# A graph network kernel: four changes of order around sparse attention (last group, late loads, mixed groups, first mask)

**Profiler page.** One profiled execution on the slowest core, in us unless ns is written; L12 is line 12 of the kernel. 1 busy time (PEld: TensorE's weight loads), 2 busy tenths in 40 slices (PEclk: granted clock), 3 DMA queues, 4 the chain that ended last, 5 costly groups with the idle time before them and its releaser, 6 DMA issues.

```text
span 1428.8 us, 19158 instructions
## 1 busy us (share of the span) xinstructions
PE 1246.0 (87%) x4768; PEld 679.2 (48%) x4768; DVE 1002.4 (70%) x1649; ACT 694.9 (49%) x2322; POOL 653.7 (46%) x717
## 2 busy tenths in 40 slices
PE   3599666665587999999999999799999999998997
PEld 2445222221232666776776776444444444443443
DVE  7525799996789999999999999577220154124067
ACT  2204466664464999999999999522100100110010
POOL 5777777777042788888888887000000000000030
PEclk7799799998788999999999999999999999999999
DMA  9813011111032899999999999700101002000001
GB/s 324 252 64 108 7 13 13 10 8 8 7 134 71 302 341 336 348 334 345 343 352 333 358 341 328 259 30 0 59 12 48 0 0 74 0 0 0 0 15 45
DMA packets 116473, 200.93 MB, mean 141 GB/s; under 512 B 53536, under 2 KB 62496, under 8 KB 116128
## 3 DMA queue, kind: packets, MB, share of 16 engines
q0 software_dynamic: 47360, 145.06, 28.6%
q1 hardware_dynamic: 69024, 54.84, 13.5%
HBM read 184.44 MB, written 15.41 MB: 140 GB/s over the span
## 4 chain that ended last, share of the span: by engine, by line
PE 60%; POOL 17%; issue 9%; DVE 8%; DMA 3%; ACT 2%; DVEq 1%; SPq 0%; ACTq 0%; POOLq 0%
POOL records L509 17%; PE ps L1490 13%; PE ps L1560 12%; PE ps L1464 10%; PE ps L1535 4%; PE ps L1575 4%; PE ps L1573 4%; PE ps L1549 4%; DVE score L1028 2%; PE ps L1524 2%; PE ps L1587 2%; PE ps L1585 2%; DMA records<-PV,row_i 2%; PE ps L1441 1%; ACT PV L686 1%
## 5 line engine op out<-in xcount | busy, mean ns | idle before, releaser
L509 POOL DMA_INDIRECT records<-PV,row_i x256 | 265.7, 1038 | 91.4 <-issue 89.6
L569 POOL TENSOR_TENSOR Xw<-Xw,VECw 128x512 f32<-128x512 f32 x8 | 11.4, 1456 | 481.4 <-PE ps L1575 481.4
L1464 PE MATMUL ps<-W,ohT 128*128 x816 | 190.0, 383 | 8.4 <-DVE PR L1023 5.7
L1560 PE MATMUL ps<-CT,Xw 128*128 128x512 f32 x384 | 168.4, 601 | 2.3 <-DVE Xw L901 2.3
L530 POOL DMA_INDIRECT KV<-kv_table,dst_i x136 | 132.7, 976 | 75.4 <-PE ps L1444 38.5
L1028 DVE TENSOR_REDUCE score<-PR 128x32 f32<-128x2048 f32 x68 | 154.7, 2274 | 0.0
L583 ACT ACTIVATE std<-var_e 128x1 f32<-128x1 f32 (+2 forms) x35 | 7.1, 204 | 249.4 <-DVE var_e L879 249.4
L1407 PE MATMUL ps<-PR,oh_b 128*128 128x512 bf16 x272 | 72.2, 412 | 57.9 <-DVE PR L986 30.1
L1464 PEld LDWEIGHTS ps<-W,ohT 128*128 128x128 bf16 x816 | 77.8, 98 | 90.3 <-issue 13.6
L1560 PEld LDWEIGHTS ps<-CT,Xw 128*128 128x128 f32 x384 | 74.0, 193 | 95.8 <-issue 92.5
L644 ACT ACTIVATE TR<-iota_c,recs 128x128 bf16<-128x128 int16 x272 | 87.3, 390 | 43.3 <-DMA recs<-records 34.6
(11 more groups left out here) (273 smaller groups left out, 2337.7 us busy)
## 6 DMA issues: line engine op xcount, KB each, us to landing
inv_degree<-codes SPq DMA_DIRECT2D x68, 128.0 KB, 4.9
W<-weights_t SPq DMA_DIRECT2D x6, 1024.0 KB, 6.5
kv_table<-PR SPq DMA_DIRECT2D x8, 516.0 KB, 2.9
Xw<-in_x SPq DMA_DIRECT2D x2, 2048.0 KB, 10.3
records<-PV,row_i POOLq DMA_INDIRECT x256
weights_t<-ACC SPq DMA_DIRECT2D x3, 1024.0 KB, 7.1
weights_t<-KV SPq DMA_DIRECT2D x3, 1024.0 KB, 7.4
KV<-kv_table,dst_i POOLq DMA_INDIRECT x136, 6.1
```

What stands on the lines that cost most here:

```text
L509: nc.gpsimd.indirect_dma_start(out=records[:, :], out_offset=bass.IndirectOffsetOnAxis(ap=row_i[:, t:t + 1], axis=0), in_=rec_src[:, t, :] ...
L1464: last = mm(ps[:, j, :], ohT[:, g % 2, j, :], Qs[:, s, at[half], :], start=s == 0, stop=s == 2)
L1560: last = mm(bank, X[:, b, m % KC * P:(m % KC + 1) * P], CT[:, b, m // KC * HALF:(m // KC + 1) * HALF], start=b == 0, stop=b == NB - 1)
```

**Starting point.**

| what | value |
|---|---|
| median of 3 runs | 1426.24 us (1422.45 to 1430.64) |
| the profiled execution, time / span | 1430.77 us / 1428.8 us |
| mean granted TensorE clock | 0.957 |
| TensorE (PE) busy | 1246.0 us, 87% |
| VectorE (DVE) busy | 1002.4 us, 70% |
| ScalarE (ACT) busy | 694.9 us, 49% |
| GpSimd (POOL) busy | 653.7 us, 46% |
| 400 to 463 us (scores): PE / DVE / ACT busy | 46.86 / 58.81 / 35.11 us of 63 |
| 463 to 880 us (groups): PE / DVE / ACT busy | 405.55 / 412.78 / 398.05 us of 417 |
| the same stretch, share of the DMA engines | 0.96 |

**Reference program.**

```python
def _sparse_attention(z, row, col, bias, Wq, bq, Wk, bk, Wv, bv, Wo, bo):
    q = (z @ Wq + bq).reshape(L, H, D)          # L = 1024, H = 8, D = 64
    k = (z @ Wk + bk).reshape(L, H, D)
    v = (z @ Wv + bv).reshape(L, H, D)
    scores = jnp.einsum('ehd,ehd->eh', q[row], k[col]) * scale + bias
    m = jax.ops.segment_max(scores, row, num_segments=L)
    p = jnp.exp(scores - m[row])
    ssum = jax.ops.segment_sum(p, row, num_segments=L)
    alpha = p / ssum[row]
    out = jax.ops.segment_sum(alpha[:, :, None] * v[col], row, num_segments=L)
    return out.reshape(L, C) @ Wo + bo
...
x = x + att
z = _ln(x, ln2_g, ln2_b)
ff = jax.nn.silu(z @ W1 + b1) @ W2 + b2
return x + ff
...
# three graph layers: neighbour mean, two 512x512 products, a norm, a residual and a layer norm
```

**Modification.** Four things change. (1) VectorE weights the values of the last group before it adds the sum of the group before, and the last group is summed in banks 0 and 1 (which the queries have left) once all products are done; its addition reads those banks. (2) The loads of x and of the vectors wait for one group less each; those of Wo and W1 stand behind them in the queue. (3) The first addition of a mixed group stands right behind `logits`, ahead of the selectors. (4) ScalarE makes the first mask before it copies the codes, and VectorE makes the first four groups' selectors at the fifth block of the scores and not ahead of them.

```diff
+        last_sums_ps = ps[:, 0:2, 0:HW]
...
+            values_done(NG - 4)
+            sp.dma_start(X[:, :, :], x.rearrange("(b p) c -> p b c", p=P)).then_inc(ld_x2, 16)
             values_done(NG - 3)
-            sp.dma_start(X[:, :, :], x.rearrange("(b p) c -> p b c", p=P)).then_inc(ld_x2, 16)
-            values_done(NG - 2)
             for s, v in enumerate((b2, l1_b, l1_g, l1_be, l3_b, bo, ln2_g, ln2_b)):
                 sp.dma_start(VEC[:, s, :], v.rearrange("(o c) -> o c", o=1).to_broadcast([P, C])).then_inc(ld_vec2, 16)
...
             act.wait_ge(ct_ready, 1)
+            mask_block(0)
             act.wait_ge(codes_full, 1)
             for i, (lo, hi) in enumerate(code_parts):
                 last = nc.scalar.copy(code_t[0:hi - lo, i * P:(i + 1) * P], codes_ps[0:hi - lo, i * P:(i + 1) * P])
             last.then_inc(codes_made, 1)
-            mask_block(0)
...
-                vec.tensor_tensor(acc, acc, sums_ps, ALU.add).then_inc(flushed, 1)
+                vec.tensor_tensor(acc, acc, last_sums_ps if g == NG - 1 else sums_ps, ALU.add).then_inc(flushed, 1)
...
-            for g in range(SEL_AHEAD):
-                selectors(g)
             for b in range(NB):
                 even_heads(b)
                 if b:
                     odd_heads(b - 1)
                 if b == NB // 2:
-                    row_selectors(0)
-                    row_selectors(1)
+                    for g in range(2):
+                        row_selectors(g)
+                    for g in range(SEL_AHEAD):
+                        selectors(g)
...
                 logits(g)
+                if g and len(units(g - 1)) == 2:
+                    flush(g - 1, 0)
                 if g + 2 < NG:
                     row_selectors(g + 2)
                 if g + SEL_AHEAD < NG:
                     selectors(g + SEL_AHEAD)
-                if g and len(units(g - 1)) == 2:
-                    flush(g - 1, 0)
+            values(NG - 1)
             flush(NG - 2, 0)
-            values(NG - 1)
             flush(NG - 1, 0)
...
-                    if u:
+                    sums = last_sums_ps if g == NG - 1 else sums_ps
+                    if g == NG - 1:
+                        pe.wait_ge(prod_done, 2 * NG)
+                    elif u:
                         pe.wait_ge(flushed, u)
...
-                            last = mm(sums_ps[:, half, :], sel[g % NSEL][:, j, :],
+                            last = mm(sums[:, half, :], sel[g % NSEL][:, j, :],
                                       pv[g % 2][:, j, half * HW:(half + 1) * HW], start=j == lo, stop=j == hi - 1)
```

**Outcome.** New time over old: 0.9971, so close to no change.

| | before | after |
|---|---|---|
| median | 1426.72 us (22 runs, 1421.01 to 1430.64) | 1423.0 us (22 runs, 1417.56 to 1425.94) |
| ratio | | 0.9971, 95% interval 0.996 to 0.9981 |
| span of the profiled execution | 1428.8 us | 1421.0 us |

The change saves 0.29%, 4.1 us by the ratio. The two profiled executions differ by 7.8 us, nearly twice that, so their spans can't be set against each other; stretches with the same start and the same end can.

The account below looks back on a forecast made before the run. The late Wo load was taken to set the projection's start, with TensorE nearly gapless from there and VectorE without gaps in the groups. Handover 4.8, mixed groups 1.2, scores 0.3, clock 0.4: 1426.2 - 6.7 = 1419.5 us, range 1413.5 to 1425.5.

Parts of the forecast that it names:

- the handover to the output projection: End of attention: last sum ends 1.95 us sooner, Wo's wait goes, first projection matmul starts at 915.0; 4.8 us saved.
- the mixed groups: TensorE's 1.43 us wait for the first addition shrinks by 0.6 to 0.8 us, four times; 1.2 us saved in all.
- The scores: VectorE starts 1.16 us sooner, but six selectors move mid-stage; a few tenths may hide in idle time: 0.3 us saved.
- The clock at the first tile: First projection tile, 5.40 us at low clock against 3.44 later, may give back 0.4 us with the shorter gap.
- The feared rival: Load of x delays last gathers and Wo, displaced vector work lengthens scores and mixed groups: about 1428 us; slower 0.06.

**Why the prediction was right, and which of its terms were not.**

The prediction was 1419.5 us, 6.7 us below before, in a range of 1413.5 to 1425.5; measured were 1423.0 us in the median and 4.1 us of gain by the ratio (0.9971, interval 0.996 to 0.9981). The range held it. The largest term and its mechanism came as forecast, the sum was too large, and a smaller term had the wrong sign.

**The main cause.** The whole gain comes from the handover to the output projection. From the last group's logits to the first projection matmul the kernel took 14.69 us before and takes 9.96 us now, 4.7 us less. With the last group's part and the sooner loads alone, without the other two parts, the kernel was 0.39% faster (ratio 0.9961, interval 0.9948 to 0.9974), which is all of the gain. The other two parts, each alone, gave none that shows (ratios 0.9999 and 1.0009). The prediction put the handover at 4.8 us.

**Why both parts are needed.** Two things have to arrive before the projection: Wo, and the transposed rows behind the last sum. Before, the sum's branch was ready first (the transposes end at 915.06 + 1.86 = 916.92 us), and Wo came 2.85 us later. The prediction read this from the row of the projection's first matmul, whose wait ended with the load of Wo, and took TensorE's 2.16 us of idle time ahead of the last sum as worth something only once that wait was gone. The runs bear it out: with the last sum alone made sooner, the wait for Wo grew to 4.18 us, the stretch stayed at 14.86 us, and the kernel became 0.13% slower (1.0013, interval 1.0003 to 1.0023). With the loads alone the wait vanished and the stretch fell to 12.60 us, 0.17% faster (0.9983, interval 0.9969 to 0.9997). Only together do they give 9.8 to 10.2 us. In the changed kernel Wo lands 10.0 us after its issue, near 913.1 us, and so 1.8 us before the first projection matmul; the prediction had it near 913.4.

The size of the wait is not a property of the code. In three kernels with the handover of before it was 2.85, 1.80 and 0.18 us, while the stretch was 14.69, 14.61 and 14.76 us: where the last sum took 5.43 us and not 3.75, or the transposes 2.82 and not 1.86, that time came out of the wait. What shows the bound is that the stretch ends with Wo's landing in all three.

**Why moving one semaphore wait moved Wo.** Nothing in the change touches the load of Wo itself. It stood in SyncE's queue behind eight loads of vectors, issued 0.47 us apart, and these behind a wait for a group. Moving that wait by one group, 6.3 us, moved Wo's issue from 3.84 us after the last exponential to 2.25 us before it. Wo's own condition (all queries picked) was fulfilled when TensorE's last queries ended, at 895.20 + 2.75 = 897.95 us, and it was issued at 909.13, right behind the last vector load. These are the rows of the kernel before:

```profile
895.20 2.75 PE L1464 MATMUL ps<-W,ohT 128*128 x12
...
905.42 0.34 SPq L449 DMA_DIRECT2D VECw<-in_L_gnn_b  x1
...
908.65 0.43 SPq L449 DMA_DIRECT2D VECw<-in_L_gnn_ln_b  x1
...
915.06 1.86 PE L1356 MATMUL ps<-ident,KV 128*128 128x128 f32 x12 [2.46 <-DVE KV L1138]
```

The Trainium skill, page DMA: Bandwidth & Descriptors, section Anatomy of one DMA — SWDGE (gpsimd) path, says that any wait for a semaphore happens on the issuing sequencer and not in the DMA engines. The trace agrees for these loads of SyncE: a load that was ready stood 11.2 us behind an earlier one's wait in the same queue.

**The step that failed: the mixed groups.** The prediction gave 1.2 us of gain to placing the first addition right behind the logits. Its sign was wrong: the four periods grew from 29.60 to 31.05 us, 1.45 us more. The same order alone in the kernel before gave 31.12 us, and all the kernels with the old order had 29.57 to 29.86 us. The reasoning knew that VectorE ran without gaps there, and still took TensorE's shorter wait for a gain; it expected that wait to shrink by 0.6 to 0.8 us, and it shrank by 0.13 (1.43 to 1.30). What it left out is the time from TensorE's half sum to VectorE's addition: in the trace of after the sum's matmuls end at 655.20 + 1.92 = 657.12 and the addition starts at 657.67, 0.55 us later. In the old order VectorE did the two selector instructions in that time, 0.6 us; in the new one it stands idle for 0.64 us and has the same work left, so the next products start 1.90 us after the logits and not 1.56. The selectors did not pass the waiting addition. The Trainium skill, page TensorE: Matmul & The Clock Gate, in its first table, calls the queue of VectorE a strict FIFO of 8, and this row agrees.

Over the whole stretch of groups less is lost. From the third group's logits to the last's the two kernels with the new order took 426.16 and 426.36 us, and the six with the old one 425.73 to 426.17 us. Set against the kernel that differs by this order alone (425.93 and 425.94 us), that is 0.2 and 0.4 us. The rest comes back in the groups behind a mixed one; behind the last of them the three periods of before are 6.34, 6.36 and 6.31 us, and those of after 6.09, 6.37 and 6.15. It shows in the selector instructions, which took 51.8 and 51.9 us in all in these two kernels with the old order and 49.8 and 50.2 us with the new; why they got shorter is not shown. In the time of the kernel the loss can't be told from zero (the order alone: ratio 1.0009, interval 0.9993 to 1.0026).

**The scores.** The prediction gave them 0.3 us. The part alone had a ratio of 0.9999 (0.9989 to 1.001). The start came 1.15 us sooner, and the selectors cost 1.17 us later; any rest can hardly be told from the spread of that stage, which took 67.09 to 70.48 us in five kernels with the old order and 69.95 to 70.41 us in three with the new. The spread goes with TensorE's granted clock over the stretch 390 to 455 us: at 0.95 the stage took 67.09 us, at 0.91 it took 69.25 and 69.45 us, and at 0.89 70.25 and 70.48 us with the old order against 69.95, 70.08 and 70.41 us with the new, 0.2 us less in the mean. That stretch in the kernel before, and in the one with only the last group changed, which runs the same code there (TensorE, its weight loads, VectorE, ScalarE, GpSimd busy; granted clock, DMA share, GB/s):

```profile
390.00:455.00 65.00, 49.94 (x195) 20.00 (x195) 58.30 (x104) 40.91 (x44) 16.24 (x20) 0.89 0.24 79
```

```profile
390.00:455.00 65.00, 48.24 (x204) 19.82 (x204) 61.64 (x110) 42.03 (x45) 18.36 (x21) 0.95 0.25 81
```

At 0.95 VectorE was busy 61.64 of 65 us, at 0.89 only 58.30. Its own work in the whole stage is the same in all eight kernels, 63.4 to 63.8 us; what differs is its waits for the score matmuls, 4.8 us in all in the kernel before (the longest 1.57) and 1.3 us with only the last group changed. These 3.5 us make up the 3.4 us between 67.09 and 70.48. So the more of the stage TensorE spends at its low level (1.2 and not 2.4 GHz), the more VectorE waits in it, although VectorE is busy for most of it.

**The clock at the first tile.** The prediction counted 0.4 us for it, and the pair of profiles seems to show 1.8 us (5.67 and 3.87 us to the second tile). Other kernels don't bear it out as a part of the change: 3.97 and 4.11 us in two kernels with the old handover, 5.13 us in one with the new. A gain of 0.4 us here is neither shown nor excluded. The third layer's sums over the neighbours vary too, 58.24 us before and 56.62 us after with the same code. These 1.8 us at the first tile and 1.6 us in the third layer are the larger part of the difference between 7.8 us in two single profiles and 3.7 us in the medians.

**The sum.** 4.7 us from the handover, less 0.2 to 0.4 us for the mixed groups, and 0 to 0.4 us from the scores, makes 4.3 to 4.9 us; measured were 4.1 us, interval 2.7 to 5.7. The forecast of 6.7 us differs from this by the 1.2 us of the mixed groups with the wrong sign and the 0.4 us of the clock. The feared rival, that the load of x (issued at 893.04 us in the changed kernel) would delay the last gathers, did not come: in the trace of after the last two periods are 6.37 and 6.15 us, before 6.36 and 6.31.

Left open: why the selectors are shorter in the new order, whether the shorter pause gives clock back at the first tile, and why the last group's part alone costs 1.8 us.

**What to carry to other kernels.**

Where a stage waits for two things, find the one whose wait ends last before moving the other; the earlier branch gives its time back only after the later one has been moved. A load's issue time is set by whatever stands ahead of it in its queue, so look there first when a transfer ends a wait. On an engine without gaps, place an instruction that waits for another engine behind work that covers the time until the release, not at the first place where its data could be ready: here two small selectors filled 0.6 us, and moving them cost 0.3 to 0.5 us at each such group. Then measure such a loss over the whole stage and not at the place alone: of 1.45 us at four groups, 0.2 to 0.4 us were left over 65 periods.

**What the runs showed of the hardware.**

From the end of a half sum on TensorE to the start of the addition that waited for it on VectorE the traces show 0.55 us (657.12 to 657.67, and 879.04 to 879.59; the ends of matmuls are modelled by the profile). The load of Wo, 1 MB, issued right behind 2 MB of vectors and ahead of 2 MB of W1, landed 10.6 us later (10.8 us in the kernel with the last group's part alone, where the next 1 MB load was issued 2.05 us behind it and not 3.5 us). Identical code in the scores took 67.09 to 70.48 us, at a granted clock of 0.95 to 0.89 in the stretch 390 to 455 us. The picking of the third group's queries, right behind the scores, took 4.09 us in the kernel before and 2.76 us in the kernel with only the last group changed, at a granted clock of 0.88 and 1.00 in the first two periods.
